# LayerNorm Newton steps and token scaling moved to GpSimd for batches 1 to 3

### What is the reference?

```python
x = L0_attn_encodings                      # 4 x 1024 x 256, float32
xn = _layernorm(x, axis=-1)                # (x - mean) / sqrt(var + 1e-5)
x = x + _L0_attn_ref(xn, w_attn, b_attn, w_proj, b_proj) + _L0_ffn_ref(xn, gate, up, down)
# attention: 16 heads of 16, causal softmax
# ffn: 256 -> 2048 -> 256, weights unpacked from 4-bit codes with scales per 32,
#      gelu_tanh(gate) * up, then down
```

### What was edited?

For batches 1 to 3 the moments, the added epsilon and the first guess (`ln_root` 0 to 2) stay on VectorE. The three Newton steps run on GpSimd, as four operations each where VectorE had three, so that a unit has 15 `ln_root` steps in place of 12; the two scalings of `ln_apply` run on GpSimd as well. Two semaphores are new (`guess_made`, `root_step`), and the moments of a unit now wait until the unit before it is scaled. The rules that place the entries are the same. Batch 0 is unchanged.

```diff
--- before.py
+++ after.py
@@ -43,6 +43,7 @@
 WSTEPS = 12
 HEADS_STEPS = ("heads_by_token", "heads_sums", "heads_norm", "heads_out")
 ROOT_STEPS = 12
+LATE_ROOT_STEPS = 15
 
 
 
@@ -105,7 +106,7 @@
             entries[at + 2 + 2 * m].append((name, b, n))
 
     def norm_steps(b, u):
-        return [("ln_moments", b, u), *(("ln_root", b, u, r) for r in range(ROOT_STEPS)), ("ln_apply", b, u)]
+        return [("ln_moments", b, u), *(("ln_root", b, u, r) for r in range(LATE_ROOT_STEPS if b else ROOT_STEPS)), ("ln_apply", b, u)]
 
 
 
@@ -369,6 +370,7 @@
             sem(n) for n in ("spread", "codes_ready", "wf_ready", "wt_full", "wt_rest", "w_hi", "w_lo",
                              "wa_hi", "wa_lo"))
         ln_loaded = [sem(f"ln_loaded{u}") for u in range(NU)]
+        guess_made, root_step = sem("guess_made"), sem("root_step")
         ln_ready, ln_hi, xs_stored = (sem(n) for n in ("ln_ready", "ln_hi", "xs_stored"))
         xt_ready = [sem(f"xt_ready{u}") for u in range(NU)]
         x_ready = [sem(f"x_ready{r}") for r in range(RING)]
@@ -633,6 +635,30 @@
                     pool.wait_ge(up_copied, i + 1)
                     nc.gpsimd.tensor_tensor(A[:, i % 2, :], A[:, i % 2, :], U[:],
                                             ALU.mult).then_inc(product, 1)
+                elif s[0] == "ln_root" and s[1] and s[3] >= 3:
+
+                    b, u, r = s[1:]
+                    var, root, work = mv[:, :, 1], rs[:, 0, :], rs[:, 1, :]
+                    if r == 3:
+                        pool.wait_ge(guess_made, (b - 1) * NU + u + 1)
+                    else:
+                        pool.wait_ge(root_step, ((b - 1) * NU + u) * (LATE_ROOT_STEPS - 3) + r - 3)
+                    if r % 4 == 3:
+                        ins = nc.gpsimd.tensor_tensor(work, root, root, ALU.mult)
+                    elif r % 4 == 0:
+                        ins = nc.gpsimd.tensor_tensor(work, work, var, ALU.mult)
+                    elif r % 4 == 1:
+                        ins = nc.gpsimd.tensor_scalar(work, work, -0.5, 1.5, ALU.mult, ALU.add)
+                    else:
+                        ins = nc.gpsimd.tensor_tensor(root, root, work, ALU.mult)
+                    ins.then_inc(root_step, 1)
+                elif s[0] == "ln_apply" and s[1]:
+                    b, u = s[1:]
+                    tile = tokens_of(b, u)
+                    pool.wait_ge(root_step, ((b - 1) * NU + u + 1) * (LATE_ROOT_STEPS - 3))
+                    for t in range(2):
+                        nc.gpsimd.tensor_scalar(tile[:, t, :], tile[:, t, :], mv[:, t, 0:1], rs[:, 0, t:t + 1],
+                                                ALU.subtract, ALU.mult).then_inc(ln_ready, 1)
                 elif s[0] == "low":
                     i = s[1]
                     pool.wait_ge(hi_done, i + 1)
@@ -767,6 +793,8 @@
                     tile = tokens_of(b, u)
                     sums, moments, roots, first = moments_of(b, u)
                     dve.wait_ge(ln_loaded[u], (b + 1) * 16)
+                    if b:
+                        dve.wait_ge(ln_ready, 2 * (b * NU + u))
                     for t in range(2):
                         last = nc.vector.bn_stats(sums[:, first + t, :], tile[:, t, :])
                     link(last)
@@ -774,7 +802,7 @@
                     for t in range(2):
                         last = nc.vector.bn_aggr(moments[:, first + t, :], sums[:, first + t, :])
                     link(last)
-                elif s[0] == "ln_root":
+                elif s[0] == "ln_root" and (s[1] == 0 or s[3] < 3):
 
                     b, u, r = s[1:]
                     sums, moments, roots, first = moments_of(b, u)
@@ -786,8 +814,12 @@
                         link(nc.vector.tensor_scalar(work.bitcast(i32), var.bitcast(i32), 1, None,
                                                      ALU.logical_shift_right))
                     elif r == 2:
-                        link(nc.vector.tensor_scalar(root.bitcast(i32), work.bitcast(i32), -1.0, float(0x5F375A00),
-                                                     ALU.mult, ALU.add))
+                        guess = nc.vector.tensor_scalar(root.bitcast(i32), work.bitcast(i32), -1.0, float(0x5F375A00),
+                                                        ALU.mult, ALU.add)
+                        if b:
+                            guess.then_inc(guess_made, 1)
+                        else:
+                            link(guess)
                     elif r % 3 == 0:
                         link(nc.vector.scalar_tensor_tensor(out=work, in0=root, scalar=-0.5, in1=root, op0=ALU.mult,
                                                             op1=ALU.mult))
@@ -796,7 +828,7 @@
                     else:
                         link(nc.vector.scalar_tensor_tensor(out=root, in0=work, scalar=1.5, in1=root, op0=ALU.add,
                                                             op1=ALU.mult))
-                elif s[0] == "ln_apply":
+                elif s[0] == "ln_apply" and s[1] == 0:
                     b, u = s[1:]
                     tile = tokens_of(b, u)
                     sums, moments, roots, first = moments_of(b, u)
```

### What did one profiled run look like?

One profiled execution on the slowest core, in us unless ns is written; L12 is line 12 of the kernel. 1 busy time (PEld: TensorE's weight loads), 2 busy tenths in 40 slices (PEclk: granted clock), 3 DMA queues, 4 the chain that ended last, 5 costly groups with the idle time before them and its releaser, 6 DMA issues.

```text
span 1250.8 us, 22894 instructions
## 1 busy us (share of the span) xinstructions
PE 1161.4 (93%) x8396; PEld 854.5 (68%) x8396; DVE 862.0 (69%) x2235; ACT 760.0 (61%) x1550; POOL 504.4 (40%) x469
## 2 busy tenths in 40 slices
PE   4779899899999999899998999989999999899998
PEld 4668676667776776677776776767656666666666
DVE  7867776697748767585866767487676667586633
ACT  3674366566665565566675665656565555566684
POOL 3434544424443344534443343534434243424333
PEclk9889999999999999999999999999999999999999
DMA  6106011323231043413212133401422033302011
GB/s 153 44 26 194 10 52 59 95 68 111 99 87 40 15 130 107 111 60 91 97 52 68 35 109 115 118 29 57 135 85 61 9 107 115 102 10 61 15 39 51
DMA packets 71535, 94.48 MB, mean 76 GB/s; under 512 B 9984, under 2 KB 57984, under 8 KB 71424
## 3 DMA queue, kind: packets, MB, share of 16 engines
q1 hardware_dynamic: 63760, 86.54, 23.1%
q10 hardware_dynamic: 7664, 6.49, 1.7%
HBM read 48.57 MB, written 44.04 MB: 74 GB/s over the span
## 4 chain that ended last, share of the span: by engine, by line
PE 66%; DVE 18%; DMA 7%; ACT 3%; issue 3%; POOL 2%; SPq 1%; POOLq 0%; ACTq 0%; DVEq 0%
PE bank L945 21%; PE bank L1122 10%; PE bank L1083 10%; PE bank L1020 10%; PE bank L1051 8%; DVE bank L852 4%; DMA QS<-qk_parts 4%; DVE MX L850 3%; PE bank L1000 3%; DMA QF<-in_L_attn_encodings 3%; PE bank L1038 2%; DVE A L903 2%; PE bank L1010 2%; DVE A L897 1%; POOL A L634 1%
## 5 line engine op out<-in xcount | busy, mean ns | idle before, releaser
L704 ACT ACTIVATE PR<-bank 128x512 f32<-128x512 f32 (+3 forms) x768 | 369.8, 492 | 352.7 <-PE bank L1051 349.3
L852 DVE CUSTOM_DVE_ANT_0 bank<-bank,causal 128x128 f32<-128x128 f32 (+3 forms) x512 | 249.2, 493 | 85.4 <-PE bank L1020 82.5
L634 POOL TENSOR_TENSOR A<-A,U 128x512 f32<-128x512 f32 x128 | 165.6, 1294 | 353.1 <-DVE A L903 353.1
L1020 PE MATMUL bank<-KS,QS 96*128 96x512 bf16 (+3 forms) x768 | 238.6, 334 | 37.4 <-DVE MX L852 16.9
L1122 PE MATMUL bank<-WD,HI 128*128 128x256 f32 x1024 | 253.6, 314 | 13.2 <-POOL LO L639 9.1
L1051 PE MATMUL bank<-QS,KS 99*128 99x512 bf16 (+3 forms) x768 | 254.8, 338 | 5.4 <-DMA QS<-MT 3.9
L945 PE MATMUL bank<-xT,WG 128*128 128x256 f32 x1536 | 250.2, 302 | 5.3 <-DVE xT L811 5.3
L945 PE MATMUL bank<-xT,WU 128*128 128x256 f32 x1536 | 250.4, 301 | 0.0
L945 PEld LDWEIGHTS bank<-xT,WG 128*128 128x128 f32 x1536 | 210.5, 192 | 29.8 <-issue 19.7
L945 PEld LDWEIGHTS bank<-xT,WU 128*128 128x128 f32 x1536 | 209.8, 192 | 19.7 <-issue 9.6
L850 DVE TENSOR_REDUCE MX<-bank 128x1 f32<-128x512 f32 x256 | 175.8, 687 | 63.6 <-PE bank L1020 62.4
(11 more groups left out here) (108 smaller groups left out, 1197.5 us busy)
## 6 DMA issues: line engine op xcount, KB each, us to landing
KS<-qk_parts SPq DMA_DIRECT2D x30, 384.0 KB, 5.9
QS<-qk_parts SPq DMA_DIRECT2D x30, 384.0 KB, 6.5
qk_parts<-PX SPq DMA_DIRECT2D x28, 384.0 KB, 2.6
head_outputs<-OD SPq DMA_DIRECT2D x32, 256.0 KB, 2.0
qk_parts<-PX SPq DMA_DIRECT2D x28, 256.0 KB, 3.0
xn_parts<-PX SPq DMA_DIRECT2D x12, 512.0 KB, 3.5
xT<-xn_parts ACTq DMA_DIRECT2D x12, 512.0 KB, 3.8
res<-in_L_attn_encodings SPq DMA_DIRECT2D x20, 256.0 KB, 3.0
```

Of the source, the lines that this page charges most:

```text
L634: nc.gpsimd.tensor_tensor(A[:, i % 2, :], A[:, i % 2, :], U[:], ALU.mult).then_inc(product, 1)
L704: nc.scalar.activation(PR[:, t % 2, h, 0:512 - off], wbank[use % 2][:, 0:512 - off], ACT.Exp, scale=0.25).then_inc(w_free, 1)
L852: nc.vector.tensor_tensor_reduce(out=bank[:, 0:w], in0=bank[:, 0:w], in1=causal[:, 512 - w:], scale=1.0, scalar=LOWEST, op0=ALU.add, op1=A ...
L1020: last = nc.tensor.matmul(dst[:, 0:k1 - k0], QS[0:KS_ROWS, g % 2, h, qb * P:(qb + 1) * P], KS[0:KS_ROWS, g % 2, h, k0:k1], start=True, sto ...
```

### What were the times without the change?

| what | value |
|---|---|
| median of 3 runs | 1254.36 us (1250.02 to 1255.06) |
| the profiled execution's own time | 1252.53 us |
| span in its profile | 1250.8 us |
| TensorE (PE) busy | 1161.4 us, 93% |
| VectorE (DVE) busy | 862.0 us, 69% |
| ScalarE (ACT) busy | 760.0 us, 61% |
| GpSimd (POOL) busy | 504.4 us, 40% |
| chain that ended last | PE 66%, DVE 18%, DMA 7%, ACT 3%, issue 3%, POOL 2% |

### What happened to the run time?

The edit cost 0.89% of the run time.

| what | before | after |
|---|---|---|
| median | 1252.33 us (4 runs, 1250.02 to 1255.06) | 1263.62 us (4 runs, 1261.97 to 1265.4) |
| the profiled execution's own time | 1252.53 us | 1265.4 us |
| span in its profile | 1250.8 us | 1263.6 us |
| PE busy | 1161.4 us | 1166.3 us |
| DVE busy | 862.0 us | 832.6 us |

The ratio is 1.0089, with a 95% interval of 1.0064 to 1.0115: slower by about 11 us. VectorE is relieved of 29 us and GpSimd takes up 61 us, and TensorE, which has the same work, ends later.

A forecast was written before the change was run, and what follows sets the result against it. The prediction took TensorE to bound the kernel, hardly waiting for VectorE outside the normalization. A loss of about 9 us less a gain of about 6 us made net +3 us, so 1257 us, range 1248 to 1268 us.

The forecast's parts named there:

- a loss of 9 us: Transpositions of batches 1 to 3: TensorE waits 8 us in batch 1, perhaps 1 us more in batches 2 and 3.
- a gain of 6 us: TensorE, with VectorE relieved: perhaps 4 of 6.9 us idle regained in batch 1's stretch, 2 us for batches 2 and 3.
- the outcome given the best chance: Whole kernel: time within 0.5% of before, chance 0.46, against 0.14 for faster and 0.40 for slower.
- TensorE waits at the four transpositions of batch 1, about 2 us each, 8 us.: Batch 1: scaling moves into its transposition's entry, losing 2.4 us lead per unit; TensorE waits 2 us for each of four.
- The two scalings take about 0.8 us each on GpSimd.: Scalings moved to GpSimd: about 0.8 us each, by its 128x256 row of 803 ns, where VectorE took 0.69.
- Batches 2 and 3 keep about 3 us of lead and lose perhaps 1 us.: Batches 2 and 3: scaling keeps four of ten entries ahead of the transposition, about 3 us; loss perhaps 1 us in all.
- VectorE is relieved of over 12 us in the stretch of batch 1, and TensorE gets back about 6 us in all.: Batch 1's stretch: 12.3 us of scaling and Newton work leaves VectorE; TensorE regains about 6 us over batches 1 to 3.
- The strongest way to the other side, 1248 us: Transpositions: GpSimd runs so little behind TensorE that scaling is in time; only the 6 us gain is left, 1248 us.

### Why the prediction had the direction and the range, and where its sum failed

The prediction was 1257 us, a loss of 9 us less a gain of 6 us, with a range of 1248 to 1268; the kernel took 1263.62 us, ratio 1.0089 (1.0064 to 1.0115). Direction and range hold, but the loss is 11 us and not 3, and the outcome given the best chance, within 0.5% (0.46), did not come. The main cause is the lost lead: because there are three more root steps, the scaling of a unit stands in the same entry of the list as the transposition that needs it, and TensorE, in its own order, waits for it. With nothing changed but the place of these steps, so that the scaling stands three entries ahead as it did before, the kernel took 1252.2 us against 1252.5, ratio 1.0001 (0.9981 to 1.0022), with all the moved work still on GpSimd.

- *TensorE waits at the four transpositions of batch 1, about 2 us each, 8 us.* Right in place and mechanism, and near in size: 2.19, 1.65, 2.83 and 3.41 us, 10.1 us in all. Before, TensorE waited 2.8 us at these transpositions, for the scaling only 0.8, so the change adds 7.3 us. At the fourth unit the kernel ran 9.2 us later than before, of 12.8 us between the two profiled spans. Not in the sum was TensorE's clock, which was lower for two short stretches around these units and cost some 3 us in the profiled execution.
- *The two scalings take about 0.8 us each on GpSimd.* Too low: 1.22 us each, 2.44 us for the pair. The 128x256 addition of 803 ns, taken as the price, was not a good measure. It did not decide much: with the scaling alone put back on VectorE at the late place the kernel still took 1261.36 us, ratio 1.0070 (1.0049 to 1.0092), as the late place cost three of the four units as much as with everything on VectorE, and at the fourth VectorE waited 4.3 us for GpSimd's last Newton step. With all on GpSimd and only the Newton steps moved earlier it took 1264.44 us.
- *Batches 2 and 3 keep about 3 us of lead and lose perhaps 1 us.* Near: TensorE waits 0.46 us for the scaling there, at two of eight units, and the kernel falls behind by about 2 us more over these units.
- *VectorE is relieved of over 12 us in the stretch of batch 1, and TensorE gets back about 6 us in all.* This is the step that failed. The relief exists: with the Newton steps and scalings left out for batches 1 to 3, and given to nobody, the kernel was 6.1 us faster, ratio 0.9951 (0.9928 to 0.9974), though the profiled executions show only 3.2 us of it up to the last transposition of batch 3. But in the changed kernel nothing of it can be seen. VectorE, relieved of about 12 us in the stretch, waited 13.7 us longer at its own share of the transposition, 17.0 us where it was 3.3. TensorE waited for the score maxima as long as before (3.1 us and 3.2 us). Gain and loss were added as if they were independent. The waits suggest that they are not: an engine that stands behind the same late transposition cannot use its free time. Even with the lead restored, where VectorE's busy time in the stretch fell to 53.45 us as forecast, the kernel only equals the one before, so handing the work to GpSimd costs about what the relief is worth. That kernel still has 2.3 us of waits at the transpositions, and in its stretch of batch 1 TensorE waits 1.9 us for the low parts of the FFN product, for which no wait shows there before.
- *The strongest way to the other side, 1248 us: GpSimd is so little behind TensorE that the scaling comes in time.* It was not: when the first transposition was due, GpSimd was busy nearly without a gap until it had scaled.

Without the gain the forecast would have been a loss of 9 us, where 11 us were measured. That 1254.36 + 9 = 1263 us comes still closer is luck: the median of the kernel before was 1254.36 us over three executions and 1252.33 us over four.

How much of the 11 us is due to the place and how much to the engine does not split into a sum. With everything on VectorE the late place cost 4.6 us, ratio 1.0037 (1.0019 to 1.0055); with the work on GpSimd it cost 11 us; with the work on GpSimd at the old place, nothing.

### What carries over to other kernels?

When steps move to another engine, count the places of the list they take and look at what stands right behind the last one: a consumer in the same entry has no lead, and an in-order engine waits there. Price the relief of the engine that gives up work only after the path through the new engine has been timed; if both meet at the same hand-over, the freed time can turn into waiting. Every hand-over of the chain needs a lead, not the last one alone: with the steps packed tighter, so that the scaling stood seven entries ahead in place of three, the kernel took 1263.06 us. GpSimd's first Newton step then stood in the same entry as VectorE's guess, and GpSimd waited there for 55.1 us in all in place of 16.2; TensorE's waits for its other work went from 10.9 to 18.9 us.

### What did the runs show of the hardware?

The same scaling, 128x256 float32 with two scalars for each partition, takes 1222 ns (median) on GpSimd and 413 ns on VectorE, a factor of 3.0 (minimum, median and maximum in ns, in the kernel after and then before):

```profile
L660 POOL TENSOR_SCALAR QF<-QF,mv,rs x24: 1217/1222/1623, 244.5 to 884.7; 128x256 f32<-128x256 f32 x24
```

```profile
L805 DVE TENSOR_SCALAR QF<-QF,mv,rs x24: 400/413/1410, 242.9 to 868.4; 128x256 f32<-128x256 f32 x24
```

The eight on VectorE in the stretch of batch 1 had a mean of 691 ns, so there the factor was only about 1.8. A Newton operation of 128x2 takes about 195 ns on GpSimd and 153 to 161 ns on VectorE. The Trainium skill, GPSIMD Engine Reference, section "Engine selection", calls GpSimd about twice as slow for operations with two inputs and "roughly line-rate" for those with one; for this operation, whose one tile input comes with two scalars for each partition, the trace does not agree, and the measured factor decides.

On VectorE some of these operations last much longer. In the kernel before the multiplication by the variance on 128x2 (L795) has a median of 161 ns and a maximum of 1234 ns; 13 of its 39 instructions lasted over 0.5 us, and each of these 13 ended 11 to 18 ns after a GpSimd instruction that had begun before it. None that began during a GpSimd instruction ended before that instruction did. One of them, from 258.86 to 259.92 us, lay beside a GpSimd operation on 128x512 from 258.62 to 259.90 us. The four of the 24 scalings (L805) that lasted over 0.9 us each ended some 150 ns after such an instruction. The means of 351 and 691 ns that the prediction read contain this.

In the stretch of batch 1 the granted clock of TensorE fell twice from 1.00 to 0.50, that is from 2.4 to 1.2 GHz, in the kernel after; in the kernel before it stayed at 1.00. The first fall, at 236.8 us, came after a wait of 2.26 us for the score maxima; the kernel before had this wait too, 2.13 us, without a fall. From 236 to 240 us, in the kernel after and then before (stretch, its length, TensorE busy and instructions, granted clock, DMA share, GB/s):

```profile
236.00:240.00 4.00, 4.00 (x21) 0.57 0.19 70
```

```profile
236.00:240.00 4.00, 3.81 (x31) 1.00 0.18 66
```

The second fall came with the transposition after the longest wait, 3.41 us. The timeline of TensorE in the kernel after, and then two stretches with the columns just given:

```profile
305.59 1.63 PE L977 MATMUL bank<-xT,WU 128*128 128x256 f32 x6
...
307.11 1.48 PE L977 MATMUL bank<-xT,WU 128*128 128x256 f32 x6
```

```profile
304.00:306.00 2.00, 1.15 (x6) 0.71 0.01 2
306.00:308.00 2.00, 2.00 (x11) 0.50 0.00 0
```

The same two groups of matmuls took 0.95 us each before, so this fall cost about 1.2 us there and 0.45 us at the transposition itself (1.08 for 0.63 us). The first fall cost about 1.5 us: TensorE was 0.5 us late ahead of it and 2.1 us behind it. Together they are some 3 of the 10.4 us by which the kernel ran late at the first unit of batch 2, so the clock is a part of the loss and not the main cause. With the lead restored the clock of the stretch 230 to 310 us was 1.00, and with the Newton steps alone moved earlier it was 0.96, as in the kernel after. Whether the late place brings the falls or they came by chance stays open.
